# Row and context tiles turned in alternating pairs, an earlier q product, and contexts in slots 14 and 15, in a fused two-layer transformer kernel

## The chip, the cores and the metric

The kernel runs on one core of one Trainium2 chip. The metric is the device time of one execution, in microseconds; lower is better. All times below come from that core. PE is the matrix engine (TensorE), DVE the vector engine (VectorE), ACT the scalar engine (ScalarE), POOL is GpSimd, and SP is the engine that issues the loads and stores.

## The reference

The input x has 4 batches of 512 rows of 512 values (float32), and the context ctx_2048 has the same shape. Two layers are applied, cut here to what matters:

```python
def L0(x):
    x = x + attention(layernorm(x) @ w_qkv + b_qkv, mask shared by the batches) @ w_ao + b_ao
    q = layernorm(x) @ w_q + b_q
    k, v = split(ctx @ w_kv + b_kv)
    x = x + attention(q, k, v, mask of each batch) @ w_co + b_co
    return x + gelu(layernorm(x) @ w1 + b1) @ w2 + b2        # 512 -> 2048 -> 512

def L1(x):
    q = layernorm(x) @ q_w + q_b
    k, v = ctx @ k_w + k_b, ctx @ v_w + v_b
    x = x + attention(q, k, v, key mask of each batch) @ cproj_w + cproj_b
    return x + gelu(layernorm(x) @ fc_w + fc_b) @ proj_w + proj_b
```

Attention has 16 heads of 32 values, with a softmax over 512 keys.

## The kernel before, in words

**Units.** The work is cut into 20 units, one for each batch of each kind: units 0 to 3 are self attention, 4 to 7 cross attention, 8 to 11 the first MLP, 12 to 15 attention with a key mask ("keys"), 16 to 19 the second MLP. Units 0 and 12 open a chain of attention units (OPENS), 7 and 15 end one (ENDS). An attention unit has 16 slots: four groups of four heads, times four tiles of 128 query rows. A slot is one "quad", the four heads of one group for one query tile.

**A slot on PE** (attention_slot, in the block of the tensor engine): scores of this quad (into banks 0 to 3), values of the quad before the last, and then four times an item turn (the 128x512 probabilities of one head of the last quad are transposed in four 128x128 pieces, into bank 4 or 5 by turns) followed by a quarter of the slot's linear job. A slot that is a multiple of four also turns the reciprocals of a group, and some slots turn a tile. Each engine has such an attention_slot, and each runs its own list in order; they meet in semaphores only.

**Linear jobs** (jobs_in). Slots 0 to 5 make the rest of q and k of this unit, slots 6 to 9 the output product "o" of the unit before, and slots 10 to 15 the first parts of the next unit: v0, v1, v2, k0, q0, v3. All of them use bank 7, so the job of a slot starts only when the last slot's job is evicted: by ACT (evict) at the start of the slot, and in keys units for q and k by ACT (the high part) and then by DVE (split_low, the low part q_lo or k_lo).

**Tiles** (tile_in). Large products are made in three passes with operands split in a high and a low part. Each attention unit of the kinds cross and keys needs four row tiles ("l": x after layernorm, for q) and four context tiles ("e": for k and v) of 128 rows. While unit u runs, those of unit n = u+1 are prepared: SP loads a tile (load_tile) into one of six buffers xin; for a row tile DVE takes statistics (tile_stats, at the end of the slot named by stats_in), and POOL normalises it (normalise_tile) one slot ahead of its turn; PE turns it at the end of its slot; ACT stages it back to xin at the start of the next slot (stage: four instructions with scale and shift for a row tile, one copy for a context tile); in that slot POOL makes the high part (tile_high) and DVE the low part (tile_low). Before, slots 5 to 8 turn the context tiles 0 to 3 and slots 9 to 12 the row tiles 0 to 3. A product waits until the low part of its last tile is there.

**Contexts** (CTX_AT). The attention result of a group is normalised by DVE (normalise) in slot 1 of the next group, and split later: context_high on ACT and context_low on DVE, in the slots that CTX_AT names. The groups are 0 to 3 of this unit, and -1 is the last group of the unit before.

**ACT in a slot** runs, in this order: the stage of the last slot's tile (it is the last entry of that slot's list, and waits for PE's turn), the eviction of the last slot's job, the last two exponents of the last quad, the context, a piece of weights (weight_high, where highs_in names one), the copies of items 0 and 1, the first exponent of this quad, the copy of item 2, the second exponent, the copy of item 3, and the copy of the reciprocals. The bank of an item turn is free when the copy two turns earlier is done.

**Weights.** Three of the four matrices of set 1 (first cross unit) are fetched and split in slots 2 to 13 of unit 3, one piece of 128 rows a slot, in the order of ROLE_ORDER (0 is q, 1 is k, 2 is v, 3 the output); the fourth in slots 14 and 15 of unit 4 and 0 and 1 of unit 5. Units 7 and 15 split weights of the MLP in slots 2 to 13.

Of the kernel before, what the change touches and what calls it, by code (L numbers as in the profile page):

```python
# [5 lines left out]
B, S, D = 4, 512, 512  # L6
# [3 lines left out]
TT = S // P  # L10
# [13 lines left out]
KINDS = ["self", "cross", "mlp", "keys", "mlp"]  # L24
UNITS = len(KINDS) * B
OPENS, ENDS = (0, 3 * B), (2 * B - 1, 4 * B - 1)
CHAINS = (range(0, 2 * B), range(3 * B, 4 * B))

SETS = 13
ROLE_ORDER = [[2, 1, 0, 3] if i == 1 else [0, 1, 2, 3] for i in range(SETS)]  # L30
HELD = [[0, 1, 2, 3]] * 2 + [[2, 1, 0, 3]] * 6 + [[0, 1, 2, 3]] * 5
EARLY = 5
LOW_ON_DVE = [(0, 0), (0, 1), (0, 3), (7, 2), (7, 3)] + [(i, slot) for i in (1, 2, 8) for slot in (2, 1, 0)] + [(1, 3)] + [(i, slot) for i in (3, 4, 5, 6, 9, 10, 11, 12) for slot in (2, 3)]
TURN_AT = UP + 3
OUT_AT = 6
RING = 3
CTX_AT = {2: -1, 10: 0, 13: 1, 14: 2}


def attends(u):  # L40
    return KINDS[u // B] != "mlp"
# [25 lines left out]
def set_of(u, part=0):  # L67

    return [0, 1, 2 + u % B + part, 7, 8 + u % B + part][u // B]
# [5 lines left out]
    return (u + 1) % 2 if kind == "self" else u % 2 if kind == "mlp" else 0  # L75


def jobs_in(u, s):

    own = [("q", u, 1), ("k", u, 1), ("q", u, 2), ("k", u, 2), ("k", u, 3), ("q", u, 3)]  # L80
    if u in OPENS:
        if s < 2:
            return [("v", u, 2 * s), ("v", u, 2 * s + 1)]
        if s < 10:
            return [own[(0, 1, 4, 3, 2, 5)[s - 2]]] if s < 8 else []
    if s < OUT_AT:
        return [own[s]]
    if s < OUT_AT + TT:
        return [("o", u - 1, s - OUT_AT)]
    n = u + 1  # L90
    if u in ENDS:
        return [("u", n, s - 10)] if s < 10 + EARLY else []
    return [[("v", n, 0)], [("v", n, 1)], [("v", n, 2)], [("k", n, 0)], [("q", n, 0)], [("v", n, 3)]][s - 10]


def tile_in(u, s):

    n = u + 1
    if attends(n) and KINDS[n // B] != "self":
        return ("e", n, s - 5) if 5 <= s < 9 else ("l", n, s - 9) if 9 <= s < 13 else None  # L100
    first = 5 if u in ENDS else 6
    return ("l", n, s - first) if first <= s < first + TT else None


def row_tile_in(u, s):

    tile = tile_in(u, s)
    return tile if tile and tile[0] == "l" else None


def stats_in(u, s):

    n = u + 1
    if attends(n) and KINDS[n // B] != "self":
        return ("l", n, (5, 6, 9, 10).index(s)) if s in (5, 6, 9, 10) else None
    return row_tile_in(u, s + 2)


def highs_in(u, s):

    own = set_of(u)
    if u in OPENS:
        return [(own, 3, s - 2)] if 2 <= s < 2 + KT else []
    if u == B:
        return [(own, 3, s - 14)] if s >= 14 else []
    if u == B + 1:
        return [(own, 3, s + 2)] if s < 2 else []
    if u == B - 1 or u in ENDS:
        n = own + 1
        if 2 <= s < 2 + 3 * KT:  # L130
            return [(n, ROLE_ORDER[n][(s - 2) // KT], (s - 2) % KT)]
    return []


class Plan:


    def __init__(self):
# [73 lines left out]
        on_dve = on_pool = 0  # L212
        for i, order in enumerate(ROLE_ORDER):
            for slot in order:
# [26 lines left out]
def xattn_program(nc, ins, out):  # L241
# [55 lines left out]
    with ctx:  # L297
# [103 lines left out]
        def dram_rows(t, u, tt):  # L401
            r = (u % B) * S + tt * P
            return t[r:r + P, :]
# [73 lines left out]
        def fetch(engine, piece):  # L477
            i, slot, kt = piece
            n = piece_no[piece]
            if n >= 2 * KT + RAW:  # L480
                wait_low(engine, pieces[n - RAW])
            engine.dma_start(w_raw[:, n % RAW, :], weights[i][slot](kt)).then_inc(w_loaded[n % RAW], 16)
# [7 lines left out]
        def slot_pieces(i, slot):  # L490
            return [(i, slot, kt) for kt in range(KT)]
# [10 lines left out]
        def _(sp):  # L502
            def load_tile(key):
                what, u, t = key
                n = x_no[key]
                if n >= XIN:
                    sp.wait_ge(x_lo, n - XIN + 1)
                if what == "e":
                    src = ctx_in
                else:  # L510
                    src = source[u // B]
                    if u >= B:
                        sp.wait_ge(stored[t], 16 * (u - B + 1))
                sp.dma_start(xin[:, n % XIN, :], dram_rows(src, u, t)).then_inc(x_loaded[n % XIN], 16)

            def load_res(u, t):
                if u:
                    sp.wait_ge(stored[t], 16 * u)
                sp.dma_start(res[:, t, :], dram_rows(source[u // B], u, t)).then_inc(res_loaded[t], 16)

            def store(what, u, t):
                sp.wait_ge(d_free, d_no[what, u, TT + t if what == "d" else t] + 1)
                sp.dma_start(dram_rows(result[u // B], u, t), res[:, t, :]).then_inc(stored[t], 16)

            def load_out_bias(phase):
                if phase and KINDS[phase - 1] == "mlp":
                    sp.wait_ge(res_biased, B * TT)
                elif phase:
                    sp.wait_ge(body_biased, B * TT * (phase if phase < 3 else 3))
                sp.dma_start(obias[:, :], ins[out_bias[phase]].rearrange("(a n) -> a n", a=1).broadcast_to([P, D]))\  # L530
                    .then_inc(bias_loaded, 16)

            def load_mask(u, qt):
                if u:
                    sp.wait_ge(s_free, QUADS * u - TT + qt + 1)
                    sp.wait_ge(mask_done, TT if u == B else plan.mask_no[u - 1, qt] + 1)
                sp.dma_start(mask[:, qt, :], dram_rows(mask_batch if u else mask_shared, u, qt)).then_inc(mask_loaded[qt], 16)

            def load_keys(u):
                if u >= 3 * B + 2:  # L540
                    sp.wait_ge(mask_done, plan.mask_no[u - 2, 0] + 1)
                sp.dma_start(mask_u8[:, u % 2, :], mask_keys[u % B:u % B + 1, :].broadcast_to([P, S]))\
                    .then_inc(key_loaded[u % 2], 16)

            def attention_slot(u, s):
                n = u + 1
                kind = KINDS[n // B]
                if u == B and s == 0:
                    load_out_bias(1)
                if kind in ("self", "mlp") and 1 <= s < 5:  # L550
                    load_tile(("l", n, s - 1))
                if attends(n) and kind != "self":
                    if 2 <= s < 4:
                        load_tile(("e", n, 2 * s - 4))
                        load_tile(("e", n, 2 * s - 3))
                    if 3 <= s < 5:
                        load_tile(("l", n, s - 3))
                    if 7 <= s < 9:
                        load_tile(("l", n, s - 5))
                if u not in OPENS and OUT_AT < s <= OUT_AT + TT:  # L560
                    store("o", u - 1, s - OUT_AT - 1)
                if s == 11:
                    for t in range(TT):
                        load_res(u, t)
                if KINDS[u // B] == "cross" and s == 0:
                    load_mask(u, TT - 1)
                if kind == "cross" and 13 <= s:
                    load_mask(n, s - 13)
                if kind == "keys" and s == 9:
                    load_keys(n)  # L570
                for piece in highs_in(u, s + 1) if s + 1 < QUADS else [] if u in ENDS else highs_in(u + 1, 0):
                    fetch(sp, piece)
                if u in ENDS and s == QUADS - 1:
                    for piece in slot_pieces(set_of(n), 3):
                        fetch(sp, piece)
# [40 lines left out]
            for name in vec_names[3:]:  # L616
                n = ins[name].shape[0] // P
# [411 lines left out]
        def _(dve):  # L1029
# [7 lines left out]
            def tile_low(key):  # L1037
                dve.wait_ge(x_hi, x_no[key] + 1)
                high, low = activations(key)
                nc.vector.tensor_tensor(low, staged(key), high.bitcast(f32), ALU.subtract).then_inc(x_lo, 1)  # L1040
# [100 lines left out]
            def attention_slot(u, s):  # L1141
# [12 lines left out]
                if tile_in(u, s - 1):  # L1154
                    tile_low(tile_in(u, s - 1))
                if s in CTX_AT and not (opens and s == 2):
                    context_low(base + CTX_AT[s])
                if s % TT == 1 and not (opens and s == 1):
# [86 lines left out]
        def _(act):  # L1245
# [103 lines left out]
            def attention_slot(u, s):  # L1349
# [3 lines left out]
                if not opening:  # L1353
# [4 lines left out]
                    exponent(G * quad - 1)  # L1358
                if s in CTX_AT and not (u in OPENS and s == 2):
                    context_high(base + CTX_AT[s])  # L1360
                for piece in highs_in(u, s):
# [122 lines left out]
```

## Time and profile before

| | before |
|---|---|
| median of 3 runs | 2129.73 us (2127.78 to 2130.55) |
| profiled execution, whole time | 2129.14 us |
| its span (first to last instruction) | 2127.3 us |
| PE busy, share of the span | 2080.3 us, 98% |
| ACT busy | 1499.8 us, 71% |
| DVE busy | 1305.4 us, 61% |
| POOL busy | 550.3 us, 26% |
| granted PE clock | 0.996 of full speed |

The attention units lie between 28 and 940 us and between 1315 and 1770 us of the span. Busy shares are means over stages with different limits: in attention all of PE, ACT and DVE are near full, in the MLP units PE alone.

### The profile page before, as it was taken

What the parts mean: (1) busy time and instruction counts of PE and PEld (TensorE: products, weight loads), DVE (VectorE), ACT (ScalarE), POOL (GpSimd) and SP (SyncE); (2) the same over time, 40 slices, a digit from 0 to 9 for tenths busy, and PEclk for the clock granted to TensorE, in tenths of its full rate; (3) what the DMA queues carried; (4) which work ended last, traced back from release to release, by engine and by line L of the source; (5) the groups of instructions that cost most, each with busy time, mean ns of one, the idle gap of its engine ahead of it and who ended that gap; (6) DMA issues with size and microseconds to landing.
All of it is one profiled execution on the core that took longest, in us unless ns stands there. A gap on an engine that the chain in (4) does not pass through costs nothing.

```text
span 2127.3 us, 44129 instructions
## 1 busy us (share of the span) xinstructions
PE 2080.3 (98%) x17026; PEld 1604.6 (75%) x17026; DVE 1305.4 (61%) x2530; ACT 1499.8 (71%) x3371; POOL 550.3 (26%) x547
## 2 busy tenths in 40 slices
PE   7999999999999999999999999999999998999999
PEld 5677777767777777777888887777777777888887
DVE  6888888898888888973332325565656663323322
ACT  5888888998888889983342345898989995334422
POOL 4202020031413232206144143120303113351420
PEclk9999999999999999999999999999999999999999
DMA  5000102121211112114223134100102023132131
GB/s 175 11 2 16 46 16 76 38 69 46 66 51 56 46 51 66 52 50 129 90 65 114 65 95 154 37 26 21 62 17 77 11 91 101 63 100 99 60 99 40
DMA packets 73655, 135.56 MB, mean 64 GB/s; under 512 B 8188, under 2 KB 8808, under 8 KB 73448
## 3 DMA queue, kind: packets, MB, share of 16 engines
q1 hardware_dynamic: 73408, 132.72, 19.2%
q8 instruction: 138, 2.26, 0.4%
q14 instruction: 69, 0.57, 0.1%
q10 hardware_dynamic: 40, 0.01, 0.0%
HBM read 111.73 MB, written 20.97 MB: 62 GB/s over the span
## 4 chain that ended last, share of the span: by engine, by line
PE 90%; ACT 3%; DVE 3%; issue 2%; POOL 0%; DMA 0%; ACTq 0%; SPq 0%
PE psum L768 19%; PE psum L769 19%; PE psum L770 18%; PE psum L882 15%; PE psum L933 8%; PE psum L918 6%; PE psum L911 3%; PE psum L874 2%; ACT probs L1297 1%; ACT xin L1254 1%; PE psum L890 1%; ACT pT L1291 1%; DVE probs L1100 1%; DVE probs L1078 0%; POOL w_lo L645 0%
## 5 line engine op out<-in xcount | busy, mean ns | idle before, releaser
L1297 ACT ACTIVATE probs<-probs,rowmin 128x512 f32<-128x512 f32 x768 | 550.6, 721 | 21.7 <-DVE rowmin L1100 19.1
L1291 ACT ACTIVATE pT<-psum 128x512 f32<-128x512 f32 x768 | 451.3, 596 | 106.6 <-PE psum L882 103.4
L882 PE MATMUL psum<-ident,probs 128*128 128x128 f32 x3072 | 470.3, 276 | 6.7 <-ACT pT L1291 6.4
L882 PEld LDWEIGHTS psum<-ident,probs 128*128 128x128 f32 x3072 | 363.9, 141 | 127.8 <-issue 46.8
L1078 DVE SCALAR_TENSOR_TENSOR probs<-psum,mask 128x2048 f32<-128x2048 f32 x128 | 293.2, 2290 | 122.0 <-PE psum L918 121.7
L1100 DVE CUSTOM_DVE_ANT_0 probs<-probs,maskadd 128x512 f32<-128x512 f32 x512 | 343.7, 714 | 3.3
L1335 ACT ACTIVATE probs<-psum,vecs 128x512 f32<-128x512 f32 x118 | 82.0, 695 | 322.5 <-PE psum L770 322.5
L933 PEld LDWEIGHTS psum<-pT,v_sb 128*32 128x32 f32 x6144 | 156.6, 110 | 123.3 <-issue 73.3
L1127 DVE TENSOR_TENSOR hT_lo<-probs,hT_hi 128x512 fp32r<-128x512 f32 x128 | 95.0, 752 | 249.0 <-ACT hT_hi L1347 249.0
L1062 DVE TENSOR_TENSOR res<-psum,res 128x512 f32<-128x512 f32 x112 | 77.0, 687 | 250.9 <-PE psum L770 250.5
L933 PE MATMUL psum<-pT,v_sb 128*32 128x128 f32 x6144 | 208.2, 276 | 4.0 <-ACT pT L1291 3.9
L768 PE MATMUL psum<-w_hi,hT_hi 128*128 128x512 f32 x512 | 200.8, 392 | 7.0 <-POOL w_lo L645 7.0
L769 PE MATMUL psum<-w_lo,hT_hi 128*128 128x512 f32 x512 | 200.4, 391 | 0.0
L770 PE MATMUL psum<-w_hi,hT_lo 128*128 128x512 f32 x512 | 200.2, 391 | 0.0
L677 POOL COPY rspread<-rinv 128x512 f32<-128x512 f32 x48 | 40.2, 838 | 617.7 <-DVE rinv L1109 592.6
L768 PE MATMUL psum<-encT_hi,w_hi 128*128 128x512 f32 x448 | 192.6, 430 | 7.1 <-DVE encT_lo L1040 7.1
L768 PE MATMUL psum<-yT_hi,w_hi 128*128 128x512 f32 x448 | 197.1, 440 | 0.0
L1321 ACT ACTIVATE w_hi<-w_raw 128x512 fp32r<-128x512 f32 x200 | 120.1, 628 | 97.1 <-DMA w_raw<-in_L_xattn_w 30.4
L1094 DVE CUSTOM_DVE_ANT_0 probs<-psum,maskadd 128x512 f32<-128x512 f32 x256 | 163.8, 682 | 36.5 <-PE psum L911 36.3
L769 PE MATMUL psum<-encT_lo,w_hi 128*128 128x512 f32 x448 | 176.4, 394 | 0.0
L770 PE MATMUL psum<-encT_hi,w_lo 128*128 128x512 f32 x448 | 176.4, 394 | 0.0
L770 PE MATMUL psum<-yT_hi,w_lo 128*128 128x512 f32 x448 | 175.9, 393 | 0.0
(96 smaller groups left out, 3671.9 us busy)
## 6 DMA issues: line engine op xcount, KB each, us to landing
w_raw<-in_L_xattn_w SPq DMA_DIRECT2D x80, 256.0 KB, 3.0
resid<-res SPq DMA_DIRECT2D x64, 256.0 KB, 2.0
xin<-resid SPq DMA_DIRECT2D x64, 256.0 KB, 4.8
res<-resid SPq DMA_DIRECT2D x64, 256.0 KB, 3.4
w_raw<-in_L_xattn_fc_w SPq DMA_DIRECT2D x40, 256.0 KB, 4.3
w_raw<-in_L_xattn_proj_w SPq DMA_DIRECT2D x40, 256.0 KB, 2.7
xin<-in_ctx SPq DMA_DIRECT2D x32, 256.0 KB, 4.9
xin<-in_x SPq DMA_DIRECT2D x16, 256.0 KB, 4.3
```

The lines of the kernel that those rows point to most:

```text
L768: mm(dst, lhs[0], rhs[0], start=first, stop=False)
L769: mm(dst, lhs[0], rhs[1], start=False, stop=False)
L770: return mm(dst, lhs[1], rhs[0], start=False, stop=last)
L882: end = nc.tensor.transpose(dst[:, kt * P:(kt + 1) * P], probs[:, n % PROBS, kt * P:(kt + 1) * P], ident[:, :])
L918: mm(bank(SCORE + g), q32[h, j, qt * P:(qt + 1) * P], k32[h, j, :], start=True, stop=True)\
L933: end = mm(psum[HD * g:HD * (g + 1), AV, qt * P:(qt + 1) * P], v_sb[:, body % 2, kt, c:c + HD], pT[:, g, kt, :], start=kt == 0, stop=kt == ...
L1078: nc.vector.scalar_tensor_tensor(out=probs[:, half:half + G, :], in0=psum[:, SCORE:SCORE + G, :], scalar=-SCALE, in1=mask[:, s % TT, :].un ...
L1094: nc.vector.tensor_tensor_reduce(out=probs[:, n % PROBS, :], in0=bank(SCORE + g), in1=maskadd[:, u % 2, :], scale=-SCALE, scalar=3.0e38, o ...
L1100: nc.vector.tensor_tensor_reduce(out=probs[:, n % PROBS, :], in0=probs[:, n % PROBS, :], in1=maskadd[:, s % TT, :], scale=1.0, scalar=3.0e ...
L1291: nc.scalar.activation(pT[:, n % G, :, :].rearrange("p k q -> p (k q)"), psum[:, TRANS + e % 2, :], ACT.Copy)\
L1297: nc.scalar.activation(probs[:, n % PROBS, :], probs[:, n % PROBS, :], ACT.Exp, bias=rowmin[:, c:c + 1], scale=-1.0, accum_out=rowsum[:, c ...
L1321: nc.scalar.activation(w_hi[:, HELD[i][slot], kt, :], raw_of(piece), ACT.Copy).then_inc(w_hi_done, 1)
```

## The change

Four parts. (1) For units u whose next unit is cross or keys, and which don't open a chain (u = 3, 4, 5, 6, 13, 14; the new function rows_first), the tiles are turned as l0, l1, e0, e1, l2, l3, e2, e3 in slots 5 to 12; statistics of the row tiles are taken in slots 3 to 6; and the loads are issued in the new order. (2) In these units the jobs of slots 10 to 15 are v0, v1, q0, v2, k0, v3, so q0 comes two slots sooner and v2 and k0 one slot later. (3) The weights of set 1 are fetched and split in the order v, q, k. (4) In every attention unit the contexts of groups 1 and 2 are split in slots 14 and 15 instead of 13 and 14.

```diff
-ROLE_ORDER = [[2, 1, 0, 3] if i == 1 else [0, 1, 2, 3] for i in range(SETS)]
+ROLE_ORDER = [[2, 0, 1, 3] if i == 1 else [0, 1, 2, 3] for i in range(SETS)]
...
-CTX_AT = {2: -1, 10: 0, 13: 1, 14: 2}
+CTX_AT = {2: -1, 10: 0, 14: 1, 15: 2}
...
+def rows_first(u):
+
+    return u not in OPENS and attends(u + 1) and KINDS[(u + 1) // B] != "self"
...
     n = u + 1
     if u in ENDS:
         return [("u", n, s - 10)] if s < 10 + EARLY else []
-    return [[("v", n, 0)], [("v", n, 1)], [("v", n, 2)], [("k", n, 0)], [("q", n, 0)], [("v", n, 3)]][s - 10]
+    ahead = [("v", n, 0), ("v", n, 1), ("v", n, 2), ("k", n, 0), ("q", n, 0), ("v", n, 3)]
+    return [ahead[(0, 1, 4, 2, 3, 5)[s - 10] if rows_first(u) else s - 10]]

 def tile_in(u, s):
     n = u + 1
+    if rows_first(u):
+        what, t = ("l", "l", "e", "e")[(s - 5) % 4], (s - 5) % 2 + 2 * ((s - 5) // 4)
+        return (what, n, t) if 5 <= s < 13 else None
...
 def stats_in(u, s):
     n = u + 1
+    if rows_first(u):
+        return ("l", n, s - 3) if 3 <= s < 3 + TT else None
...
-                if attends(n) and kind != "self":
+                if rows_first(u):
+                    if s in (0, 3):
+                        load_tile(("l", n, 2 * (s // 3)))
+                        load_tile(("l", n, 2 * (s // 3) + 1))
+                    if s == 2:
+                        load_tile(("e", n, 0))
+                        load_tile(("e", n, 1))
+                    if 7 <= s < 9:
+                        load_tile(("e", n, s - 5))
+                elif attends(n) and kind != "self":
                     if 2 <= s < 4:
                         load_tile(("e", n, 2 * s - 4))
                         load_tile(("e", n, 2 * s - 3))
```

## Rows read from the trace of the kernel before

**Rows 1.** The page: busy time of PE, its share of the span, instructions.

```profile
PE 2080.3 (98%) x17026; PEld 1604.6 (75%) x17026; DVE 1305.4 (61%) x2530; ACT 1499.8 (71%) x3371; POOL 550.3 (26%) x547
```

**Rows 2.** Windows, unit 5: slots 8 and 11 to 15; window, length, busy by engine.

```profile
653.38:661.36 7.98, 7.83 (x78) 5.78 (x77) 6.85 (x13) 6.29 (x14) 4.35 (x5) 1.00 0.09 33
...
675.76:683.13 7.37, 7.37 (x74) 5.32 (x73) 7.09 (x14) 7.26 (x20) 5.03 (x4) 1.00 0.00 1
683.13:691.11 7.98, 7.82 (x77) 5.77 (x76) 6.49 (x12) 7.49 (x18) 1.56 (x2) 1.00 0.13 35
691.11:698.25 7.14, 6.96 (x69) 4.79 (x68) 5.82 (x9) 6.49 (x16) 2.54 (x2) 1.00 0.15 38
698.25:705.07 6.82, 6.82 (x69) 4.89 (x68) 6.79 (x14) 6.82 (x17) 2.23 (x1) 1.00 0.15 41
705.07:711.84 6.77, 6.77 (x70) 4.86 (x69) 6.13 (x13) 5.66 (x14) 0.00 (x0) 1.00 0.28 94
```

**Rows 3.** Windows, unit 3: slots 11, 12 and 13.

```profile
444.84:452.76 7.92, 7.52 (x73) 5.31 (x73) 7.85 (x16) 7.82 (x21) 3.47 (x4) 1.00 0.21 79
452.76:460.84 8.08, 8.00 (x78) 5.71 (x77) 6.92 (x14) 7.76 (x19) 1.56 (x2) 1.00 0.10 32
460.84:468.49 7.65, 6.95 (x69) 4.79 (x68) 6.64 (x12) 7.63 (x20) 2.54 (x2) 1.00 0.11 37
```

**Rows 4.** Windows, unit 4: slot 14.

```profile
583.20:590.31 7.11, 7.01 (x69) 4.81 (x68) 7.08 (x16) 7.11 (x18) 2.23 (x1) 1.00 0.24 76
```

**Rows 5.** Windows, unit 7: slots 4 and 6.

```profile
854.09:861.29 7.20, 7.20 (x74) 5.36 (x73) 6.69 (x14) 6.30 (x15) 3.69 (x4) 1.00 0.15 39
...
868.49:876.05 7.56, 7.38 (x73) 5.28 (x72) 7.18 (x15) 7.36 (x18) 3.47 (x4) 1.00 0.01 2
```

**Rows 6.** Windows, keys: unit 12 slots 13, 14; 13 slots 6, 12; 15 slots 6, 13.

```profile
1410.62:1418.01 7.39, 6.87 (x74) 4.98 (x73) 4.63 (x12) 7.37 (x20) 0.62 (x1) 1.00 0.12 35
1418.01:1424.61 6.60, 6.60 (x72) 5.06 (x72) 5.09 (x12) 6.07 (x15) 0.00 (x0) 1.00 0.01 2
...
1472.09:1479.12 7.03, 7.03 (x78) 5.55 (x77) 4.91 (x13) 6.08 (x14) 0.62 (x1) 1.00 0.15 40
...
1514.77:1522.42 7.65, 7.65 (x82) 5.94 (x82) 3.91 (x11) 7.37 (x18) 1.84 (x3) 1.00 0.12 36
...
1695.66:1703.42 7.76, 7.30 (x78) 5.58 (x78) 5.50 (x14) 7.36 (x18) 3.46 (x4) 1.00 0.00 0
...
1744.86:1751.60 6.74, 6.74 (x73) 4.97 (x72) 4.20 (x11) 6.64 (x16) 0.00 (x0) 1.00 0.07 26
```

**Rows 7.** Timeline, start and length: unit 4's slot 13 (from 576.06); a context stage.

```profile
576.17 1.51 ACT L1254 ACTIVATE xin<-psum,vecs 128x128 f32<-128x128 f32 x4 [0.19 <-PE psum L874]
...
578.03 0.74 ACT L1297 ACTIVATE probs<-probs,rowmin 128x512 f32<-128x512 f32 x1
...
579.44 0.74 ACT L1313 ACTIVATE ctxT_hi<-ctx,vecs 128x512 fp32r<-128x512 f32 x1
580.06 1.09 ACT L1291 ACTIVATE pT<-psum 128x512 f32<-128x512 f32 x2
580.81 0.63 PE L882 MATMUL psum<-ident,probs 128*128 128x128 f32 x4 [0.18 <-ACT pT L1291]
...
653.49 0.60 ACT L1250 ACTIVATE xin<-psum 128x512 f32<-128x512 f32 x1 [0.42 <-PE psum L874]
```

**Rows 8.** Timeline, slot 6 of unit 15 (from 1695.66): DVE and PE.

```profile
1697.88 0.75 DVE L1137 SCALAR_TENSOR_TENSOR q_lo<-psum,vecs,q_hi 128x512 fp32r<-128x512 f32 x1 [2.73 <-ACT q_hi L1277]
1698.69 0.50 PE L768 MATMUL psum<-w_hi,ctxT_hi 128*128 128x512 f32 x1 [0.46 <-DVE q_lo L1137]
```

**Rows 9.** Timeline, slot 4 of unit 7 (from 854.09): POOL and DVE.

```profile
858.00 0.86 POOL L677 COPY rspread<-rinv 128x512 f32<-128x512 f32 x1
858.32 1.09 DVE L1100 CUSTOM_DVE_ANT_0 probs<-probs,maskadd 128x512 f32<-128x512 f32 x1
```

**Rows 10.** DMA issues: size, microseconds from issue to landing.

```profile
xin<-resid SPq DMA_DIRECT2D x64, 256.0 KB, 4.8
```

## The prediction

> **What bounds the kernel now.** I read the page first: PE is busy for 98% of the span [rows 1], so only time in which PE waits, or in which its work is stretched by a wait, can be won. Next I noted when PE begins the scores of each slot and cut the attention phases there with the windows view. A slot is the unit of account: one quad's scores, values and four turned items, one linear job in quarters, and at most two extra turns. Undisturbed it takes 6.77 us in self and cross units (705.07) [rows 2]; an extra turn (reciprocals or a tile) adds 0.43, which gives the 7.20 of [rows 5], and both give 7.63. In keys units the three lengths are 6.60, 7.03 and 7.46; the first two stand in [rows 6]. What a slot takes above its length is PE's loss there.
>
> Unit 5 loses 0.35 in slot 8 (7.98), 0.17 in slot 11, 0.35 in slot 12, 0.37 in slot 13 and 0.05 in slot 14 [rows 2]; unit 6 repeats this within 0.02. Unit 3, which also splits weights in slots 2 to 13, loses 0.72, 0.45 and 0.88 in slots 11 to 13 [rows 3]. Unit 4 is like unit 5, but splits a piece in slot 14 and loses 0.34 there [rows 4]. Of the keys units, 12 loses 0.79 in slot 13; 13 and 14 lose the same, and 0.19 in slot 12; 15 loses 0.14 in slot 13 [rows 6].
>
> The timeline of unit 4's slot 13 shows why [rows 7]. ACT's program in a slot is: the last slot's stage, the eviction of its job, two exponents, the context, a weight piece, and only then the first copy of probabilities. PE's third item turn needs the bank that this copy empties. The row stage starts 0.11 into the slot and takes 1.51 (four instructions); the exponents follow 1.86 after its start, so stage and v eviction step by 1.39 and 0.47; the exponents step by 1.41, the context by 0.62. The copies then start 4.00 into the slot (580.06) and PE's turn 4.75 (580.81). The slot lost 0.37, so the turn was due at 4.38, and **copies that start by 3.63 cost nothing**. Unit 3's slot 13 has one weight piece more and loses 0.51 more: that is the piece's step.
>
> **The change part by part.**
>
> *Order of turns.* A row stage costs 1.51, a context stage 0.60 in one instruction [rows 7], 0.9 less. Each runs in the slot after its turn. Row stages fell in slots 10 to 13 and now fall in 6, 7, 10, 11; context stages in 8, 9, 12, 13. This holds for units 3 to 6, 13 and 14. No instruction is added. The row statistics (0.87 us of DVE a tile) move from slots 5, 6, 9, 10 to 3 to 6, ahead of the pinched slots.
>
> *Slot 13* of these units loses 0.9 of stage and 0.62 of context, and evicts q instead of v (0.1 more). Unit 3's copies start at 4.00+0.51-0.9-0.62+0.1 = 3.1, below 3.63. Gain: 0.88 in unit 3, 0.37 in each of units 4 to 6, 0.79 in each of units 13 and 14 (where the in-order DVE also held the row minima behind the context). Unit 12 keeps the old order, but its context leaves slot 13: 4.00-0.62 = 3.4, gain 0.79. Unit 15 gains its 0.14.
>
> *Slot 14* no longer inherits a late slot 13: 0.34 in unit 4, 0.05 in each of 5 and 6.
>
> *Slot 15* gets the context. The fullest is unit 4's: 0.1, k eviction 0.6, exponents 1.4, context 0.62, weight 0.51 gives 3.2, under 3.63 by 0.4: nothing. Slot 14 of unit 12 has a k eviction and a context today and takes 6.60 [rows 6]. Units 0 to 2 and 7 have more room: nothing.
>
> *Slot 12* keeps its 0.35 in cross units: slot 8 has it too with a context stage, and both end with reciprocals and a tile. Unit 3 comes down from 8.08 to that 7.98, gain 0.10. In units 13 and 14 the exponents, which the reciprocals wait for, come 0.9 earlier: gain 0.19, bound 0.
>
> *Slot 11.* Units 4 to 6 still stage a row and evict v, start at 3.4: gain 0.17, if the late end of slot 10 goes with the statistics; bound 0. In unit 3 the piece makes it 3.9, a loss of 0.26 against today's 0.72: gain 0.46. Slot 10 has the same ACT work before and after.
>
> *Slot 6* is the price. It now has a row stage ahead of the q eviction. Unit 7 has just this today, with a weight piece, and takes 7.56 [rows 5]: unit 3 pays 0.36. Without the piece (units 4 to 6) the start is 3.5: nothing, upper bound 0.36 each. In keys units the job's bank is free only after DVE has made q_lo, and DVE waits for the eviction. Unit 15 has this order today: q_lo runs from 1697.88 for 0.75, and the o product starts at 1698.69, with PE idle 0.46 before it [rows 8]; the slot takes 7.76 against the 7.03 of unit 13 [rows 6]. Units 13 and 14 pay 0.73 each; below that the bound is 0. In the new slot 13 the q eviction stands behind the short stage, as q's does in unit 13's slot 6 today (7.03): nothing.
>
> *Slots 4 and 5* get the normalising of two row tiles on POOL, ahead of the reciprocals' spread. Unit 7 does so today: the spread comes right behind, 3.9 into the slot, and a row minimum beside it takes 1.09 [rows 9], yet the slot takes 7.20 [rows 5]. Nothing. The Trainium skill, page "SBUF — State Buffer", section "Who interferes with whom", says a VectorE instruction with two SBUF inputs and a GpSimd one that reads SBUF block each other whole. The lengthened row minimum agrees; by that rule alone, with no slack behind it, six such clashes of about 0.4 would take 2.4 us off the gain.
>
> *Loads and queues.* SP issues the same loads; two row tiles go out in slot 0 instead of in slots 3 and 4, and a load lands in 4.8 [rows 10] against some 20 us until its statistics. The last two context loads wait for row tile 0 to be split, in slot 6, and are read in slot 11. The q product in slot 12 needs row tile 3, which is turned in slot 10 and split in slot 11 about 5 us ahead; its weight pieces come first now (slots 6 to 9). The k product in slot 14 has its last context tile split in slot 13. All that queues behind these waits stays in place.
>
> **The sum.** Unit 3: 0.88+0.10+0.46-0.36 = 1.08. Unit 4: 0.37+0.34+0.17 = 0.88. Units 5 and 6: 0.37+0.05+0.17 = 0.59 each. Unit 12: 0.79. Units 13 and 14: 0.79+0.19-0.73 = 0.25 each. Unit 15: 0.14. Together 4.57 us (6.39 of gains, 1.82 of new losses). The profiled execution took 2129.14 (span 2127.3): 2124.6. The runs' median is 2129.73: **2125.2**.
>
> **Rivals.** What a measurement of this kernel can tell from no change is 0.2%, 4.3 us.
>
> *Slot 6 costs in every unit* (0.22). If the row stage ahead of the q eviction costs 0.73 in all six units, by any of ACT's later waits, 0.37+3x0.73 = 2.56 more goes: a gain of 2.0, 2127.7. For it: the stage is the same in all. Against it: cross units need no q_lo, and a start of 3.5 is under 3.63, though only by 0.1.
>
> *The change doesn't reach the stalls* (0.08). If slots 11 to 13 are held by DVE rather than by ACT, the late row minima stay, and gains shrink to unit 12, 13 and 14's contexts less slot 6: about 1 us, 2128.7. Against it: PE's row names ACT's copy [rows 7].
>
> *The keys units pay nothing* (0.10): 1.46 more gain, 6.0, 2123.7. Against it: [rows 8].
>
> *Slower: contexts in slot 15* (0.03). If slot 15 with a context costs what unit 3's slot 13 does, 0.88, in all 12 attention units, 10.6 is lost against 4.6 won: 2135.7. It decides from 0.73 a slot, which needs copies 0.4 later than summed even to begin; the 6.60 of unit 12's slot 14 speaks against it.
>
> The forecast has 0.57, with its own range of 3.5 to 5.7 won, 2124.0 to 2126.2. With the bounds (slot 11, slot 6 of cross units, unit 4's slots 14 and 15: 2.2 won at the least; 6.3 at the most) and the first rival, the range is 2123.0 to 2128.2. The 4.3 line runs just below my figure: nearly two thirds of the forecast's share lie beyond it, and the keys rival wholly, and a little of the others by the measurement's spread: faster 0.50, same 0.46, slower 0.04.
>
> **What would show it.** Slot 13 at 6.8 in units 3 to 6 and 6.6 in 12 to 14; slot 6 at 7.56 in unit 3, 7.20 in 4 to 6, 7.76 in 13 and 14, there with PE's o product waiting for DVE q_lo; slot 12 still 7.98 in cross units; slots 14 and 15 at 6.77 or 6.60. I am wrong if slot 6 of units 4 to 6 exceeds 7.3, if slots 14 and 15 grow, or if slot 11 keeps its length.

## The result, and the profile after

| | before | changed |
|---|---|---|
| median | 2127.78 us (2124.89 to 2130.66, 15 runs) | 2124.77 us (2121.07 to 2126.68, 15 runs) |
| ratio of the runs | | 0.9982, 95% interval 0.9974 to 0.9989 |
| profiled execution, its span | 2129.14, 2127.3 us | 2124.12, 2122.3 us |

The changed kernel takes 0.18% less, 3.8 us by the ratio. The gain is clear of zero and inside the 0.2% that I had set as the bound of "the same"; the interval reaches from 2.3 to 5.5 us and holds the forecast of 4.57.

Windows of the changed kernel, unit 5, slots 8 and 11 to 15, as in [rows 2]; after the window come its length and the busy time of PE, PEld, DVE, ACT and POOL:

```profile
651.73:659.70 7.97, 7.82 (x78) 5.77 (x77) 6.84 (x13) 6.29 (x14) 4.43 (x5) 1.00 0.09 33
...
674.11:681.31 7.20, 7.20 (x73) 5.36 (x72) 5.63 (x12) 6.95 (x18) 0.61 (x1) 1.00 0.00 1
681.31:689.27 7.96, 7.82 (x77) 5.78 (x76) 6.47 (x12) 6.77 (x15) 1.59 (x2) 1.00 0.12 35
689.27:696.04 6.77, 6.77 (x70) 4.87 (x69) 5.45 (x10) 5.58 (x12) 2.54 (x2) 1.00 0.12 40
696.04:702.80 6.76, 6.76 (x69) 4.86 (x68) 6.63 (x14) 6.53 (x17) 2.24 (x1) 1.00 0.32 100
702.80:709.57 6.77, 6.77 (x69) 4.86 (x68) 6.10 (x14) 6.24 (x15) 0.00 (x0) 1.00 0.33 114
```

Slot 11 is 0.17 shorter, slot 13 0.37 and slot 14 0.06; slots 8 and 12 keep their 0.35. ACT's busy time in slot 13 fell from 6.49 to 5.58. Next, unit 3's slots 6, 11, 12 and 13 [rows 3] and unit 4's slot 14 [rows 4]:

```profile
407.94:415.50 7.56, 7.39 (x73) 5.28 (x72) 7.18 (x15) 7.36 (x18) 0.61 (x1) 1.00 0.13 38
...
445.52:453.00 7.48, 7.39 (x73) 5.29 (x72) 6.41 (x12) 7.27 (x18) 0.61 (x1) 1.00 0.29 105
453.00:460.97 7.97, 7.83 (x77) 5.79 (x77) 6.68 (x13) 7.18 (x16) 1.59 (x2) 1.00 0.12 33
460.97:467.74 6.77, 6.77 (x70) 4.87 (x69) 5.84 (x11) 5.99 (x13) 2.54 (x2) 1.00 0.15 42
...
581.88:588.66 6.78, 6.78 (x70) 4.83 (x69) 6.65 (x14) 6.78 (x18) 2.24 (x1) 1.00 0.30 94
```

And the keys units [rows 6]: unit 12's slot 13, unit 13's slots 6, 12 and 13, unit 15's slots 6 and 13:

```profile
1405.48:1412.07 6.59, 6.59 (x73) 5.03 (x73) 4.42 (x11) 6.56 (x18) 0.61 (x1) 1.00 0.14 40
...
1466.14:1473.90 7.76, 7.30 (x77) 5.58 (x76) 4.91 (x13) 6.96 (x17) 0.61 (x1) 1.00 0.11 36
...
1509.55:1517.01 7.46, 7.46 (x81) 5.97 (x80) 3.91 (x11) 6.39 (x15) 1.23 (x2) 1.00 0.11 35
1517.01:1523.61 6.60, 6.60 (x73) 5.05 (x73) 4.99 (x12) 6.09 (x15) 0.61 (x1) 1.00 0.17 42
...
1689.23:1697.00 7.77, 7.31 (x77) 5.58 (x76) 5.51 (x14) 7.36 (x18) 3.46 (x4) 1.00 0.00 0
...
1738.46:1745.06 6.60, 6.60 (x73) 5.06 (x72) 4.42 (x11) 6.34 (x15) 0.00 (x0) 1.00 0.15 38
```

Slot 6 of unit 13 has its new price: 7.76 against 7.03. The timeline of that slot (from 1466.14; start, length, engine) is the one of unit 15 [rows 8], now in a unit that had been free of it:

```profile
1466.24 1.51 ACT L1274 ACTIVATE xin<-psum,vecs 128x128 f32<-128x128 f32 x4 [0.43 <-PE psum L894]
...
1467.63 0.70 ACT L1297 ACTIVATE q_hi<-psum,vecs 128x512 fp32r<-128x512 f32 x1
...
1468.37 0.75 DVE L1157 SCALAR_TENSOR_TENSOR q_lo<-psum,vecs,q_hi 128x512 fp32r<-128x512 f32 x1 [3.33 <-ACT q_hi L1297]
...
1469.17 0.50 PE L788 MATMUL psum<-w_hi,ctxT_hi 128*128 128x512 f32 x1 [0.46 <-DVE q_lo L1157]
```

**Where the rest of the time moves.** Comparable slots are all those of units 1 to 6, of 7 and 15 without their last, of 12 without its first, and of 13 and 14. They sum to 1223.70 us before and 1219.10 after: 4.60 less. Outside them the profiled executions differ mainly by where the granted clock of PE was low. Windows of the kernel before, 1310 to 1330 us, and of the changed one, 84 to 100 us (the mean clock is the third number from the end):

```profile
1310.00:1330.00 20.00, 16.97 (x85) 12.63 (x84) 7.86 (x20) 9.54 (x19) 0.00 (x0) 0.83 0.44 150
```

```profile
84.00:100.00 16.00, 12.49 (x130) 8.31 (x130) 12.46 (x23) 13.93 (x34) 4.98 (x6) 0.89 0.12 34
```

A mean of 0.83 over 20 us is 6.8 us at 1.2 GHz instead of 2.4, beside waits (PE is busy for 17.0 of these 20; the clock fell within a wait of PE of 3.0 us for DVE's k_lo). That dip fell on the start of unit 12. In the execution after, the dip there is half as long (3.4 us), and another fell on slots 8 and 9 of unit 0, which the change does not touch. The clock fell there at the end of PE's waits of 1.05 us for ACT's copies and 0.95 us for the spread in slot 8; the kernel before has the same two waits there (1.05 and 0.95 us) at full clock, so these waits alone don't decide it. Each run has a clock of its own, 0.994 to 0.998 over its span. A straight-line fit through the runs of all kernels, each kernel with its own level, gives 1.5 us for each 0.001; for the kernel before it uses the 44 runs made beside the experiments. At 0.995 the median is 2129.9 before (4 runs) and 2125.2 after (7 runs); at 0.996, 2128.4 (23) and 2123.5 (4). At equal clock the change is worth 4.4 us by the fit. The changed kernel's runs had a mean of 0.9957 against 0.9962 of those 44, which would take back 0.8.

### The profile page after: what moved, and what is told of

It reads as the page before. It is cut to its first block, busy times and chain, and to the rows that moved or that the text cites. A ratio compares the mean times of both kernels' runs of the same rounds, so it can differ in the third digit from the quotient of the medians.

```text
span 2122.3 us, 44129 instructions
## 1 busy us (share of the span) xinstructions
PE 2077.6 (98%) x17026; PEld 1605.2 (76%) x17026; DVE 1305.4 (62%) x2530; ACT 1500.3 (71%) x3371; POOL 545.8 (26%) x547
## 4 chain that ended last, share of the span: by engine, by line
PE 93%; ACT 2%; DVE 2%; issue 2%; POOL 1%; DMA 0%; ACTq 0%; SPq 0%; DVEq 0%; POOLq 0%
PE psum L788 19%; PE psum L789 19%; PE psum L790 19%; PE psum L902 16%; PE psum L953 8%; PE psum L938 6%; PE psum L931 3%; PE psum L894 2%; PE psum L910 1%; ACT pT L1311 1%; ACT probs L1317 1%; DVE probs L1120 0%; DVE encT_lo L1060 0%; POOL w_lo L665 0%; ACT xin L1274 0%
## 5 line engine op out<-in xcount | busy, mean ns | idle before, releaser
L789 PE MATMUL psum<-yT_lo,w_hi 128*128 128x512 f32 x448 | 176.1, 393 | 0.0
```

The costliest lines, as they stand in the source:

```text
L789: mm(dst, lhs[0], rhs[1], start=False, stop=False)
```

## The experiments

All times are against the kernel before. "Slots" is the change in the sum of the comparable slots in the profiled execution, "equal clock" the difference by the fit above.

| kernel | median us | ratio (95%) | slots | equal clock |
|---|---|---|---|---|
| changed | 2124.77 | 0.9982 (0.9974 to 0.9989) | -4.60 | -4.4 |
| contexts only | 2126.11 | 0.9989 (0.998 to 0.9998) | -4.74 | -4.1 |
| order only | 2128.74 | 1.0009 (1.0 to 1.0018) | -1.63 | -1.7 |
| evict first | 2123.84 | 0.9981 (0.9972 to 0.9989) | -7.96 | -6.8 |
| low part later | 2120.13 | 0.9965 (0.9953 to 0.9978) | -7.86 | -7.5 |
| both mends | 2117.62 | 0.995 (0.9939 to 0.9962) | -11.06 | -10.9 |
| more work on ACT | 2135.66 | 1.0035 (1.0023 to 1.0047) | +1.80 | +4.8 |
| both mends, old order | 2117.49 | 0.9953 (0.9941 to 0.9965) | -9.52 | -9.0 |
| new order for cross only | 2126.27 | 0.9989 (0.998 to 0.9997) | -5.80 | -4.6 |

**1. Contexts only.** On the kernel before:

```diff
-CTX_AT = {2: -1, 10: 0, 13: 1, 14: 2}
+CTX_AT = {2: -1, 10: 0, 14: 1, 15: 2}
```

> The kernel before with the contexts alone moved to slots 14 and 15. My theory (the copies of item 0 start late and hold PE's third item turn; the context in slot 13 is 0.62 of that): slot 13 becomes 6.77 in units 4 to 6, 7.03 in unit 3 (row stage, v eviction, weight piece: 0.26 left), 6.60 in units 12 to 15; slot 14 becomes 6.77 in unit 4; slots 6, 11 and 12 stay as before. Gain 0.62 + 0.71 + 0.42 + 0.42 + 3 x 0.79 + 0.14 = 4.7 us, as much as the whole change (4.6). Rival (the order of the tiles carries the gain, because the row stage is the larger load): slot 13 keeps about 0.3 in every unit and the gain is under 2.5 us.

Windows of this kernel: unit 5's slots 11 to 14, then unit 13's slots 12 and 13.

```profile
674.76:682.10 7.34, 7.34 (x73) 5.31 (x73) 7.09 (x14) 7.24 (x20) 5.06 (x4) 1.00 0.00 1
682.10:690.09 7.99, 7.83 (x78) 5.79 (x77) 6.50 (x12) 7.48 (x18) 1.56 (x2) 1.00 0.11 35
690.09:696.85 6.76, 6.76 (x69) 4.86 (x69) 5.44 (x10) 6.19 (x15) 2.54 (x2) 1.00 0.14 40
696.85:703.62 6.77, 6.77 (x70) 4.87 (x69) 6.64 (x14) 6.63 (x17) 2.23 (x1) 1.00 0.14 41
...
1509.14:1516.79 7.65, 7.65 (x81) 5.96 (x81) 3.91 (x11) 7.36 (x18) 1.83 (x3) 1.00 0.12 36
1516.79:1523.39 6.60, 6.60 (x73) 5.04 (x73) 4.43 (x11) 6.58 (x18) 0.61 (x1) 1.00 0.15 41
```

Slot 13 is clean with the row stage still in it, and unit 3's slot 13 took 7.05 where 7.03 was expected. Unit 4's slot 14 took 6.83, not 6.77. **This one line carries as much as the whole change**: 4.74 in slots against 4.60, 4.1 us against 4.4 at equal clock.

**2. Order only.** On the changed kernel, the diff of run 1 reversed.

> The changed kernel with the contexts back in slots 13 and 14. My theory: slot 13 of units 4 to 6 is free, since a context stage, a q eviction and a context start the copies 3.2 into the slot; unit 3 loses about 0.1 there; units 13 and 14 have 6.60 in slot 13 and still 7.76 in slot 6; unit 12 keeps 7.39 in slot 13 and unit 15 6.74. Gain about 3.6 us against the kernel before. Rival (contexts alone carry the gain): under 1 us.

This missed: 1.63 in slots instead of 3.6, and the median lies even above that of the kernel before, with a clock of 0.994 in 9 of the 11 runs. Slot 13 is clean, as expected (6.84 in unit 3), but slot 14 grew to 7.19 in units 5 and 6, 7.39 in unit 4, 7.12 in unit 3, where slot 15 grew too (6.97). Unit 5 in this kernel, slots 13 (from 691.01) and 14 (from 697.77): first the windows, then DVE, ACT and PE.

```profile
691.01:697.77 6.76, 6.76 (x69) 4.87 (x69) 5.44 (x9) 5.46 (x12) 2.54 (x2) 1.00 0.13 40
697.77:704.96 7.19, 6.83 (x69) 4.89 (x68) 7.16 (x16) 7.13 (x17) 2.24 (x1) 1.00 0.31 96
```

```profile
695.24 0.69 DVE L1060 TENSOR_TENSOR encT_lo<-xin,encT_hi 128x512 fp32r<-128x512 f32 x1
695.84 0.74 DVE L1140 SCALAR_TENSOR_TENSOR ctxT_lo<-ctx,vecs,ctxT_hi 128x512 fp32r<-128x512 f32 x1
696.50 0.68 DVE L1134 TENSOR_TENSOR ctx<-psum,ctx 128x512 f32<-128x512 f32 x1
697.11 0.68 DVE L1120 CUSTOM_DVE_ANT_0 probs<-probs,maskadd 128x512 f32<-128x512 f32 x1
...
697.83 0.72 ACT L1317 ACTIVATE probs<-probs,rowmin 128x512 f32<-128x512 f32 x1 [1.13 <-DVE rowmin L1120]
...
699.27 1.08 PE L953 MATMUL psum<-pT,v_sb 128*32 128x128 f32 x32 [0.36 <-ACT pT L1311]
```

DVE has three things ahead of the second row minimum in slot 13: the tile's low part, the context's, and the normalising of a group. The exponent waits 1.13 us for it, the last copy goes over into slot 14, and the values wait for that copy. In the kernel before, the same queue stood behind PE's stall of 0.37. So in cross units the context in slot 13 has two prices, one on ACT in slot 13 and one on DVE in slot 14, and only moving the context removes both. In units 13 and 14 it is not so: with the new order alone their slots 13 and 14 take 6.62 and 6.60, and either part of the change is enough there.

**3. Evict first.** On the changed kernel, ACT's stage goes behind the eviction at the start of the next slot:

```diff
                         if key[0] != "o":
                             evict(key)
+                    if tile_in(u, s - 1):
+                        stage(tile_in(u, s - 1))
                     exponent(G * quad - 2)
...
-                if tile_in(u, s):
-                    stage(tile_in(u, s))
```

> The changed kernel with ACT's order turned at the start of a slot: the last slot's job is evicted first, the tile staged behind it. My theory (the row stage ahead of the q eviction delays q_lo, on which the o product's bank waits): slot 6 of units 13 and 14 goes from 7.76 to 7.03, that of unit 15 to about 7.5 (its weight piece still starts the copies at 4.0), all other slots stay: 1.7 us faster than the changed kernel, 6.3 faster than before. Rival (the row stage's own length fills ACT in slot 6, wherever it stands): slot 6 stays at 7.7 and nothing is won.

Slot 6 of units 13 and 14 is 7.03, as expected, and the slots sum to 3.4 less than in the changed kernel instead of 1.7. The ratio shows none of it (0.9981 against 0.9982): unit 0, which is outside the sum, lost 1.9 us, and 8 of the 11 runs had a clock of 0.994. More than expected was won where ACT is fullest: unit 15's slot 6 7.13, unit 7's 7.21, unit 3's slots 6 and 11 7.21 and 7.20. Slot 6 of unit 13 in this kernel (from 1466.07), ACT:

```profile
1465.17 0.59 ACT L1311 ACTIVATE pT<-psum 128x512 f32<-128x512 f32 x1
1465.74 0.69 ACT L1297 ACTIVATE q_hi<-psum,vecs 128x512 fp32r<-128x512 f32 x1
1466.33 1.50 ACT L1274 ACTIVATE xin<-psum,vecs 128x128 f32<-128x128 f32 x4
```

The eviction starts 0.33 before the slot, in the time in which ACT had waited for PE's tile turn (0.43 in the timeline above). So it is not only reordered but hidden. For unit 0's loss the trace shows another engine. POOL and DVE in unit 0's slot 8:

```profile
89.88 3.66 POOL L683 TENSOR_SCALAR xin<-xin,moments,rstd 128x512 f32<-128x512 f32 x1
93.49 0.61 POOL L697 COPY rspread<-rinv 128x512 f32<-128x512 f32 x1
89.88 0.65 DVE L1120 CUSTOM_DVE_ANT_0 probs<-probs,maskadd 128x512 f32<-128x512 f32 x1
90.45 0.69 DVE L1060 TENSOR_TENSOR yT_lo<-xin,yT_hi 128x512 fp32r<-128x512 f32 x1
```

The same normalising and first row minimum in the changed kernel (slot 8 from 85.16):

```profile
88.41 2.08 POOL L683 TENSOR_SCALAR xin<-xin,moments,rstd 128x512 f32<-128x512 f32 x1
88.95 0.76 DVE L1120 CUSTOM_DVE_ANT_0 probs<-probs,maskadd 128x512 f32<-128x512 f32 x1
```

In the changed kernel this normalising starts 3.25 into the slot and takes 2.08; here it starts 3.66 into it, together with DVE's first row minimum, and takes 3.66. PE waited 2.8 us for the spread behind it, against 0.95 in the changed kernel. The Trainium skill, page "SBUF — State Buffer", section "Who interferes with whom", says that a VectorE instruction with two SBUF inputs contends with a GpSimd one that reads SBUF, and that issue order decides which of them is blocked. The trace agrees where both start together: the normalising is 1.58 longer, and DVE's instructions beside it take their usual time. It does not show POOL, where it starts first, keeping DVE out: in the changed kernel the row minimum that starts 0.54 behind the normalising takes 0.76 and is not held for the 2.08. The clock from 84 to 100 us was 0.79 here and 0.89 in the changed kernel, so not all of the 1.9 is the spread's. Run 5, which keeps the old stage in units 0 to 2, has 7.78 and 6.35 in unit 0's slots 8 and 9, at full clock, like the kernel before (7.81 and 6.34).

**4. Low part later.** On the changed kernel:

```diff
-                if tile_in(u, s - 1):
+                if tile_in(u, s - 1) and s % TT:
                     tile_low(tile_in(u, s - 1))
...
                 for g in range(1, G):
                     row_minimum(u, s, g)
+                    if g == 1 and tile_in(u, s - 1) and s % TT == 0:
+                        tile_low(tile_in(u, s - 1))
```

> The changed kernel with DVE's low part of the tile behind the second row minimum instead of ahead of it, in slots 8 and 12 only. These slots have reciprocals and a tile turn and lose 0.34 in cross units. My theory: the second exponent waits for the second row minimum, the last copy for it, and PE's tile turn for that copy; 0.6 us sooner, the wait is gone: slots 8 and 12 from 7.97 to 7.63 in units 3 to 6, slot 8 of unit 7 too, 7.82 to 7.63 in units 0 to 2: 3.7 us faster than the changed kernel, 8.3 faster than before. Rival (two extra turns of PE and the spread on POOL set these slots): they stay at 7.97.

Unit 5's slots 8 and 12 in this kernel:

```profile
650.89:658.52 7.63, 7.63 (x77) 5.79 (x76) 6.71 (x13) 5.91 (x14) 4.43 (x5) 1.00 0.09 34
...
680.12:687.76 7.64, 7.64 (x78) 5.80 (x77) 6.35 (x12) 6.39 (x15) 1.59 (x2) 1.00 0.11 36
```

Both are at the undisturbed length, as is slot 8 of unit 7; units 1 and 2 won 0.03 or 0.04 instead of 0.19 each. Together 3.3 us less in slots than the changed kernel. The second exponent, without its wait, starts 5.58 into slot 8 instead of 5.97.

**5. Both mends** (runs 3 and 4 together; units 0 to 2 keep the old stage).

> The changed kernel with both mends: ACT evicts the last slot's job before it stages the tile (from unit 3 on; units 0 to 2 keep the old order, since unit 0 lost 1.9 us by it), and DVE makes the tile's low part behind the second row minimum in slots 8 and 12. If the two stalls are independent, as I hold, the slots give 4.6 (the change) + 3.2 (low part, as its own run showed) + 3.2 (eviction: 0.6 in unit 3, 0.75 in each of units 13 and 14, 0.6 in unit 15, 0.36 in unit 7, 0.2 in unit 12) = 11 us less than before, a ratio of about 0.995. Rival (both free the same wait, so the second adds nothing): 8 us.

11.06 in slots and 0.995 in time: the two are independent. Its slots are the shortest of all kernels here; by the time run 7 is as fast.

**6. More work on ACT.** On the changed kernel, ahead of context_high, once in slot 14 and twice in slot 15:

```diff
+                for _ in range(again):
+                    nc.scalar.activation(ctx32[:, group % 2, :], ctx32[:, group % 2, :], ACT.Copy).then_inc(again_done, 1)
+                    repeats[0] += 1
+                    act.wait_ge(again_done, repeats[0])
```

> The changed kernel with added work on ACT: ctx32 is copied onto itself ahead of the context, once in slot 14 and twice in slot 15 of every attention unit (outputs unchanged), about 0.79 us each with its own wait. My theory (only a first copy that starts after 3.63 into the slot costs, 3.49 in keys units): slot 14 starts its copies at 3.4 to 3.5 and stays as it is, except in unit 4 (3.9 with its weight piece, 0.3 longer); slot 15 starts them at 4.3 and is 0.65 to 0.8 longer in each unit, 1.2 in unit 4: 9 us slower than the changed kernel. Rival (ACT's busy time itself is the bound): each added microsecond counts, 12 x 2.4 = 28 us.

Unit 1, slots 14 and 15 (windows), and ACT and PE in slot 15 (from 247.94):

```profile
241.17:247.94 6.77, 6.77 (x70) 4.86 (x69) 6.03 (x12) 6.74 (x16) 0.00 (x0) 1.00 0.01 2
247.94:255.10 7.16, 6.96 (x70) 4.79 (x69) 6.49 (x14) 7.09 (x17) 0.00 (x0) 1.00 0.01 2
```

```profile
250.04 1.28 ACT L1336 ACTIVATE ctx<-ctx 128x512 f32<-128x512 f32 x2
251.36 0.72 ACT L1339 ACTIVATE ctxT_hi<-ctx,vecs 128x512 fp32r<-128x512 f32 x1
251.99 1.06 ACT L1313 ACTIVATE pT<-psum 128x512 f32<-128x512 f32 x2
...
252.71 0.52 PE L904 MATMUL psum<-ident,probs 128*128 128x128 f32 x3 [0.20 <-ACT pT L1313]
```

An added copy cost 0.66, not 0.79. The first copy of probabilities starts at 251.99, 4.05 into the slot: 0.42 past the 3.63 of the prediction, and the slot is 0.39 longer. In unit 3's slot 15 it starts at 4.70, 1.07 past, and the slot is 1.04 longer. In units 0 to 2 the added work in slot 14 cost nothing; its copies start at 3.38. Twelve times three copies are 24 us of ACT; the slots grew by 6.4 us against the changed kernel (unit 0 and the last slots of units 7 and 15 not counted; 9.2 by the fit at equal clock), and the rival of 28 falls. Unit 4's slot 14 (from 584.38) grew by 0.62 instead of 0.3:

```profile
587.52 0.72 ACT L1339 ACTIVATE ctxT_hi<-ctx,vecs 128x512 fp32r<-128x512 f32 x1
588.15 0.62 ACT L1347 ACTIVATE w_hi<-w_raw 128x512 fp32r<-128x512 f32 x1
588.67 1.06 ACT L1313 ACTIVATE pT<-psum 128x512 f32<-128x512 f32 x2
```

Its copies start at 4.29, 0.66 past 3.63: the rule of 3.63 holds, and what I had too early was the start. They start at 3.61 in the changed kernel, not at 3.4. The same holds for slot 14 of units 3, 5 and 6 (copies at 3.76 or 3.77, 0.11 longer, where I had expected nothing), slot 15 of units 5 and 6 (4.16, 0.50 longer), and slot 15 of units 13 and 14 (4.05, which is 0.56 past their 3.49, 0.56 longer).

**7. Both mends, old order.** Run 5 with tiles, jobs and weights as before the change.

> As the run with both mends, but with the tiles, jobs and weights in the order of the kernel before (contexts in slots 14 and 15). My theory: with the eviction first, the new order has no price in keys units any more and keeps its gain in slots 11 to 13 of units 3 to 6: this kernel is 1 us slower than the run with both mends. Rival (the order of tiles is worth nothing by itself): the two are within 0.3 us in the sum of their slots.

1.54 us more in slots than run 5. In unit 3, slots 11 to 13 take 7.93, 7.80 and 6.93 against 7.20, 7.64 and 6.76; slot 11 of units 4 to 6 takes 7.34 against 7.20. The times (0.9953 and 0.995) don't tell the two apart. Tiles, jobs and weights were only moved together, here and in run 2, so what each of the three is worth is not shown.

**8. New order for cross units only.** On the changed kernel:

```diff
-    return u not in OPENS and attends(u + 1) and KINDS[(u + 1) // B] != "self"
+    return KINDS[(u + 1) // B] == "cross"
```

> The changed kernel with the new order of tiles and jobs only ahead of cross units (units 3 to 6); units 13 and 14 go back to context tiles first. My theory: slot 6 of these two returns to 7.03 (0.73 each won), slot 12 to 7.65 (0.19 each lost), slot 13 stays at 6.60 since the context has left it: 1.1 us faster than the changed kernel, 5.7 faster than before. Rival (slot 13 of keys units needs the context stage ahead): slot 13 back at 7.0 or more, nothing won.

Unit 13 took 7.03 in slot 6, 7.65 in slot 12 and 6.60 in slot 13; slots gained 1.20 over the changed kernel, where 1.1 was expected. With run 1 this splits the change: the contexts give 4.74, the new order ahead of cross units 1.06 on top, and the new order ahead of keys units takes 1.20 back. The median of this kernel shows nothing of that: 8 of its 12 runs had a clock of 0.994, where its median is 2127.4 against 2130.5 before. Its fitted gain of 4.6 is 1.2 short of its slots; its four runs at a higher clock lie 5.3 to 6.1 below the kernel before's at the same clock, near the 5.8 of the slots, the eight at 0.994 only 3.0. Why, stays open. (Run 3's is 1.1 short, by unit 0.)

## Why the prediction was right, and where it missed

*What bounds.* That copies starting by 3.63 into a slot cost nothing, and later ones by their lateness, held in the changed kernel (unit 3's slot 11: 3.90, 0.28 lost) and in every slot with added load (run 6). It is not the only bound: slots 8 and 12 are held by DVE's second row minimum (run 4), slot 14 of run 2 by the same, and slot 6 of units 13 and 14 by q_lo, with copies at 3.48.

*Slots 13 and 14.* 0.88, 0.37, 0.79, 0.14, 0.34 and 0.05 were all measured within 0.02. But I gave the gain of slot 13 to the stage and the context together, on ACT. Runs 1 and 2 show that in cross units the context is what matters: without it the row stage may stay; with it DVE is late even where ACT isn't. So the order alone, which by the prediction's account takes 0.9 us off ACT in slot 13, only moves that loss to slot 14. In units 13 and 14 either part is enough. I had DVE only as a rival, at 0.08, and for every unit. That rival holds for the order alone in cross units, not for the change.

*Slot 15.* No loss: 6.77 and 6.60 everywhere. The slower rival is out. But the room was not the 0.4 of the prediction, and unit 4's slot is not the fullest: its copies start at 3.28, and those of unit 3 (slot 15 from 474.51) 3.47 into the slot, which leaves 0.16. In unit 4's slot 14 they start at 3.61, which leaves 0.02.

```profile
477.98 1.07 ACT L1311 ACTIVATE pT<-psum 128x512 f32<-128x512 f32 x2
```

*Slots 11 and 12.* 0.46, 0.17 and 0.10 expected, 0.44, 0.17 and 0.11 measured; keys units' slot 12 0.19, as expected. The 0.17 rested on a condition, that slot 10's late end goes with the statistics. In unit 5's slot 10 the mask instruction starts 0.20 sooner without the statistics ahead of it, and the first row minimum, which no longer runs beside POOL's normalising, takes 0.69 instead of 0.81. Together that is the 0.31 by which slot 11's copies now start sooner (3.48 instead of 3.79). So the statistics are about two thirds of it; the rest is POOL's normalising, which the prediction did not name here.

*Slot 6.* 0.36 in unit 3, nothing in units 4 to 6 (7.19 to 7.20), 0.73 in units 13 and 14. The first rival and the keys rival are out. Run 3 shows that the order of stage and eviction makes this price.

*Slots 4 and 5, loads.* 7.20 and 7.21 in cross units, 7.03 in keys units. In unit 5's slot 4 the row minimum beside the spread takes 1.09 and the slot 7.20 all the same, so the clash is there, and the 2.4 us that six of them would cost without slack are not lost. There is no wait of PE or DVE for a tile's load.

*The sum.* 4.57 expected, 4.60 measured in slots, 5.0 in the one profiled execution, 4.4 at equal clock, 3.8 by the ratio. The step that missed is the last one, from the sum to the time: I laid the whole 4.57 on the median and gave "faster by over 0.2%" the larger chance, 0.50 against 0.46. The ratio fell on the other side of that bound. The slightly lower clock of the changed kernel's runs would account for it, but the interval of 2.3 to 5.5 us lies on both sides of 4.3, so the side is partly chance. That the median of 2124.77 comes within 0.5 of the forecast 2125.2 is partly luck too: the forecast started from 2129.73, the median of three runs, and 15 runs of the same kernel gave 2127.78, 2 us less. What is shown is that time follows the clock from run to run. Whether the change itself makes low-clock stretches more frequent stays open: runs 1, 2, 3, 6 and 8 had 0.994 in most executions, the changed kernel in 1 of 15, the kernel before in 3 of 44.

## What to carry to other kernels

In an engine's list that repeats, find the first instruction whose lateness another engine feels, and its latest harmless start in the period; work ahead of it costs only what it pushes beyond that start, and the same work a slot later can be free. Put what frees a bank for another engine ahead of what only fills a buffer, most of all where the engine waits at that point anyway. Test the parts of a change one by one: here one line carried as much as the whole change, while the larger rearrangement paid back in one kind of unit what it won in another.

## What the runs showed of the hardware

- A tensor_scalar on POOL took 2.08 us when it began ahead of DVE's row minima and 3.66 when it began 0.4 us later in the slot, together with one (run 3). The row minimum that began 0.54 behind the first took 0.76, not much over the usual 0.69. A row minimum beside the spread took 1.1 instead of 0.69.
- Four ACT instructions of 128x128 from PSUM took 1.50 us, one of 128x512 0.60.
- The granted clock over a run varied from 0.994 to 0.998 with the same code, and each 0.001 went with 1.5 us. That spread is wider than the effects of most of the edits above, while slot lengths repeated within 0.02 us.
